# A fused LRU and mixture-of-experts layer on eight cores: the second weight group's down projections on split operands, with the recurrence's drives and the skip term moved

## The chip, the cores and the metric

The kernel runs on 8 cores of one Trainium2 chip. Each core computes 512 of the 4096 tokens with the same weights; the cores exchange nothing. The time is that of the slowest core, in microseconds of the device, as the median of several executions. Each core has TensorE (matrix products, PE in the profile, PEld its weight loads), VectorE (DVE), ScalarE (ACT), GpSimd (POOL) and SyncE (SP), each with a queue of its own that it works through in order, and 16 DMA engines.

## The reference

The input is (16, 256, 128) in float32. After a layer norm, two branches are added to it: a linear recurrent unit over the 256 positions, and a feed-forward part with a shared expert and 64 routed experts of which each token uses 8.

```python
x = L0_attn_inputs
xn = _layernorm(x)
# recurrent unit: complex state of 128, decay and rotation per channel
Bu = einsum('hd,btd->bth', (B_re + 1j*B_im) * exp(gamma_log), xn)
h_t = diag_lambda * h_(t-1) + Bu_t
lru = einsum('bth,dh->btd', h, C_re + 1j*C_im).real + xn * D_skip
# feed-forward: shared expert of width 176, 64 routed experts of width 88
rw = _route(xn, gate_w, gate_bias)        # (tokens, 64), 8 of them not zero
expert_out = vmap(lambda g, u, d: silu(xn @ g.T) * (xn @ u.T) @ d.T)(Wg, Wu, Wd)
ffn = einsum('eth,te->th', expert_out, rw) + silu(xn @ Sg.T) * (xn @ Su.T) @ Sd.T
out = x + lru + ffn
```

## The kernel before

The hidden columns of all experts are cut into 46 units of 128: units 0 and 1 are the shared expert, units 2 to 45 the routed ones, four units to a group, groups 0 to 10. Group 0 is units 2 to 5, group 1 units 6 to 9, group 2 units 10 to 13, and so on. A unit has three steps on TensorE: the gate and the up product (`gate_and_up(u)`, into a bank of PSUM each) and the down product (`down(u)`, L1046 or L990 to L992), which all units add up in the bank `p_y`. Between them stand `silu(u)` on ScalarE (L647), `up(u)` (times the routing weight, L798) and `product(u)` (L813) on VectorE.

TensorE multiplies in two ways. `three_passes` (L990 to L992) has both operands as a high part, rounded to the type fp32r, and a low part, the rest: high by high, low weight by high, high by low. A full down (L1046) multiplies the float32 operands as they are; the trace shows two records for each. Which units have a full down is in `FULL_GROUPS`, besides the two shared ones: groups 0, 1 and 10. All others need `hi(u)` on ScalarE (L659), the cast of the unit's hidden values to the high part, and a low part, the difference: `lo(u)` on GpSimd (L525), or `unit_lo(u)` on VectorE (L907) for most even units from 16 on, whose hidden values stay in the PSUM bank of their gate until then.

Weights come in blocks: block 3i is group i's gate, 3i+1 its up, 3i+2 its down weights. For groups 0 to 3 they arrive raw; ScalarE copies the high part (`block_hi`, L617), GpSimd subtracts for the low part (`block_lo`, L480). For groups 4 to 9 three steps replace this: `high_part(i)`, a DMA that GpSimd issues (L487) and that rounds on its way; `negate(i)` on ScalarE (L635); and `low_part(i)`, an accumulating DMA, issued by GpSimd (L492) after negate(i). Each such DMA carries 768 KB.

The order on each engine is written out by hand as slots, one slot for each unit: in slot u GpSimd does, in this order, the low_part and high_part of that slot (`LOW_SLOT`, `HIGH_SLOT`), lo(u), the blocks of `SLOT_OF`, and what `between` names, such as `gamma` (three small powers and sums). ScalarE does silu(u), the hi that trails it (`HI_TRAIL`: hi(u-3) up to slot 15, then hi(u-2)), `drive_out`, the blocks, `negate` (`NEGATE_SLOT`), and `recurrence`. VectorE does up(u), its `recurrence` pieces (the skip term `carry`, the scans), product(u), and unit_lo(u-1). On TensorE the downs trail the gates by `DOWN_TRAIL`; the two drives of the recurrence, `drive(0)` and `drive(1)` (three passes each into the bank `p_s`), stand behind down 6 and down 8, so TensorE's order is unit 11, down 6, drive 0, down 7, unit 12, down 8, drive 1, unit 13, down 9, unit 14, down 10, unit 15. drive(1) waits until `drive_out(0)` has copied the first drive out of `p_s`.

Hidden values, high and low parts lie in rings of six, so product(u) waits for what still reads unit u-6 (`wait_place_free`), and a gate waits until its bank is free (`wait_bank_free`): for a unit in `DVE_LO` the bank is free only after its unit_lo. From unit 16 on the gates go round four banks, so unit 30's gate follows unit 26's.

Of the kernel before, what the change touches and what calls it, by code (L numbers as in the profile page):

```python
# [17 lines left out]
F32 = mybir.dt.float32  # L18
F32R = mybir.dt.float32r
ALU = mybir.AluOpType  # L20
# [35 lines left out]
def build(nc, x_tok, x_feat, small, shared_down, lru_mats, routed, out):  # L56
# [3 lines left out]
    PG = E // NG  # L60
    R = P // E
    GROUPS, _, KINDS, GU, _ = routed.shape
    SC = shared_down.shape[1]
    SH = 48
# [5 lines left out]
    U = SC + GROUPS * GU  # L70
    W = GU * P
    BLOCKS = GROUPS * KINDS
    BANKS = 3
    RING = 6
# [4 lines left out]


    HI_TRAIL = ((16, 3), (U, 2))
    DOWN_TRAIL = ((7, 7), (10, 6), (11, 5), (15, 4), (40, 5), (U, 4))
    FULL_GROUPS = (0, 1, GROUPS - 1)
    SUMMED_GROUPS = range(4, GROUPS - 1)
    W_RING = 5
    RAW_RING = 4
# [4 lines left out]
    with ctx:  # L91
        def sb(name, shape, dt=F32):
            return ctx.enter_context(nc.sbuf_tensor(name, shape, dt))
# [4 lines left out]
        def sem(name):  # L98
            return ctx.enter_context(nc.semaphore(name))
# [40 lines left out]
        hid_parts = [sb(f"hid_{h}", [P, RING, T], F32R) for h in ("hi", "lo")]  # L140
# [81 lines left out]
        shared_hi_ready, shared_lo_ready = sem("shared_hi_ready"), sem("shared_lo_ready")  # L222
        lru_hi_ready, lru_lo_ready = sem("lru_hi_ready"), sem("lru_lo_ready")
        w_hi_ready = sem("w_hi_ready")
        first_lo_ready, w_lo_ready, lo_dve = sem("first_lo_ready"), sem("w_lo_ready"), sem("lo_dve")

        early_ready, pre_ready = sem("early_ready"), sem("pre_ready")
        g_ready, u_ready, silu_ready, up_ready, hid_ready, hi_ready, lo_ready, y_done = (
# [12 lines left out]
        def rows(u):  # L241
            return SH if u == 1 else P
# [40 lines left out]

        FULL = [u for u in range(U) if u < SC or (u - SC) // GU in FULL_GROUPS]
        SPLIT = [u for u in range(U) if u not in FULL]
        HEAD_BLOCKS = [0, 1, 3, 4, 6, 7]
        SLOT_OF = {9: 7, 10: 8, 8: 9, 11: 10, BLOCKS - 3: U - 10, BLOCKS - 2: U - 9}
        HIGH_SLOT = {5: 4, 9: 5} | {GU * i - 12: i for i in SUMMED_GROUPS[2:]}
        NEGATE_SLOT = {11: 4} | {GU * i - 6: i for i in SUMMED_GROUPS[1:]}
        LOW_SLOT = {10: 4} | {GU * i - 7: i for i in SUMMED_GROUPS[1:]}  # L290
        LATER_BLOCKS = sorted(SLOT_OF, key=SLOT_OF.get)
        BLOCK_ORDER = HEAD_BLOCKS + LATER_BLOCKS

        DVE_LO = [u for u in SPLIT if u >= FOUR_GATES and u % 2 == 0 and u not in (28, 30)]
        POOL_LO = [u for u in SPLIT if u not in DVE_LO]

        def slot_blocks(u):
            return [b for b in LATER_BLOCKS if SLOT_OF[b] == u]

# [21 lines left out]
        def wait_hi(eng, u):  # L321
            eng.wait_ge(hi_ready, SPLIT.index(u) + 1)

        def wait_lo(eng, u):
            if u in DVE_LO:
                eng.wait_ge(lo_dve, DVE_LO.index(u) + 1)
            else:
                eng.wait_ge(lo_ready, POOL_LO.index(u) + 1)

# [57 lines left out]
        def hid_place(u):  # L387

            if u < EARLY:
                return early_silus[u][0:rows(u), :]  # L390
            return banks[GATE_BANK[u]][:, :] if u in DVE_LO else hid[:, u % RING, :]
# [41 lines left out]
        def _(pool):  # L433
# [49 lines left out]
            def high_part(i):  # L483

                if i >= W_RING:
                    pool.wait_ge(y_done, last_unit(i - W_RING) + 1)
                pool.dma_start(group_parts(i, 0), group_source(i)).then_inc(high_loaded[i], 16)  # L487
# [35 lines left out]
            def lo(u):  # L523
                wait_hi(pool, u)
                pool.tensor_tensor(hid_parts[1][:, u % RING, :], hid[:, u % RING, :],  # L525
                                   hid_parts[0][:, u % RING, :].bitcast(F32), ALU.subtract).then_inc(lo_ready, 1)
# [64 lines left out]
            def state_lo_im():  # L591
                state_lo(1)

            between = {9: gamma, 15: clamp, 18: re_cos, 20: im_sin, 22: im_cos, 23: re_sin,
                       29: out_re_cos, 30: out_im_sin, 32: h_re, 33: out_re_sin, 34: out_im_cos, 36: h_im, 37: state_lo_re,
                       40: state_lo_im}
            for u in range(EARLY, U - GU):
                if u in LOW_SLOT:
                    low_part(LOW_SLOT[u])
                if u in HIGH_SLOT:  # L600
                    high_part(HIGH_SLOT[u])
                if u in POOL_LO:
                    lo(u)
# [6 lines left out]
        def _(act):  # L610
# [44 lines left out]
            def hi(u):  # L655
                wait_hid(act, u)
                if u - RING in SPLIT:
                    act.wait_ge(y_done, u - RING + 1)
                act.copy(hid_parts[0][:, u % RING, :], hid_place(u)).then_inc(hi_ready, 1)  # L659
# [52 lines left out]
            def state_hi_im():  # L712
                state_hi(1)

            recurrence = {6: weight_out, 11: angle, 13: turns, 14: whole_turns, 23: decay_table, 18: sine, 19: cosine,
                          20: drive_tables, 37: state_hi_re, 40: state_hi_im}
            DRIVE_OUT_SLOTS = [11, 13]

            def lru_hi():
                act.wait_ge(lru_loaded, 16)  # L720
# [3 lines left out]
            for u in range(U):  # L724
# [3 lines left out]
                for v in trailing(u, HI_TRAIL):  # L728
                    if v in SPLIT:
                        hi(v)  # L730
                if u in DRIVE_OUT_SLOTS:
                    drive_out(DRIVE_OUT_SLOTS.index(u))
                for b in head.get(u, []) + slot_blocks(u):
                    block_hi(b)
                if u in NEGATE_SLOT:
                    negate(NEGATE_SLOT[u])
                if u == 8:
# [5 lines left out]
        def _(dve):  # L743
# [57 lines left out]
            def weighted(u):  # L801

                dve.wait_ge(weight_T_ready, 1)
                dve.wait_ge(pre_ready, u + 1)
                dve.scalar_tensor_tensor(hid_place(u), early_silus[u], ROUTED_SCALE, p_s[:, :],
                                         ALU.mult, ALU.mult).then_inc(hid_ready, 1)
# [101 lines left out]
                                  ALU.subtract).then_inc(lo_dve, 1)  # L908


            angle, turns, less = (angles[:, k, :] for k in range(3))

            def turned(name):
# [19 lines left out]
            def carry():  # L933
# [1 line left out]
                dve.scalar_tensor_tensor(carried, x_T[:, :], col_in(D_SKIP), x_res[:, :],  # L935
                                         ALU.mult, ALU.add).then_inc(carried_ready, 1)

            recurrence = {12: [(carry,)], 15: [(turned, "less_a")], 16: [(turned, "less_b")],
                          24: [(rotated, "in_re")], 26: [(rotated, "in_im")],
                          27: [(scan, 0, 0), (scan, 0, 1)], 28: [(scan, 1, 0)], 29: [(scan, 1, 1)],  # L940
                          }
            for u in range(EARLY, U):
                up(u)
                for f, *k in recurrence.get(u, []):
                    f(*k)
                if u < U - 1:
                    product(u)
                if u - EARLY + SC < EARLY:
                    weighted(u - EARLY + SC)
                if u - 1 in DVE_LO:  # L950
                    unit_lo(u - 1)
            last_product()
# [12 lines left out]
        def _(pe):  # L965
# [99 lines left out]
            def drive(k):  # L1065

                pe.wait_ge(lru_lo_ready, 1)
                if k == 0:
                    pe.wait_ge(weight_T_ready, 1)
                    wait_hid(pe, EARLY - 1)  # L1070
                else:
                    pe.wait_ge(drive_moved, 1)
                three_passes(p_s[:, :], [w[:, 1 - k, :] for w in lru_w], x_parts, True, True).then_inc(drive_ready, 1)
# [36 lines left out]
                        (g_ready, u_ready)[kind], 1)  # L1110


            DRIVE_BEHIND = [6, 8]

            first_gate_and_up()
            for u in range(1, U):
                if u == SC:
                    first_routed()
                else:
                    gate_and_up(u)  # L1120
                for v in trailing(u, DOWN_TRAIL):
                    down(v)
                    if v in DRIVE_BEHIND:
                        drive(DRIVE_BEHIND.index(v))
            down(U - 4)
            join()
            down(U - 3)
# [57 lines left out]
```

## Time and profile before

| what | value |
|---|---|
| three runs | 115.37, 115.94, 115.99 us; median 115.94 |
| profiled execution | 115.37 us |
| its span, from the first to the last instruction | 113.6 us on core 7, the slowest; 113.1 on the fastest |
| busy: TensorE | 109.6 us, 96% of the span |
| busy: VectorE, ScalarE, GpSimd | 83.8, 69.7 and 79.8 us |
| DMA | 14.89 MB in 3895 packets |

All times in the rows are microseconds from the start of the span. The time of the execution is 1.8 us longer than the span, which holds only the instructions of the kernel. A busy TensorE is not one at its peak, since its passes overlap and their ends are modelled; the distance from one start to the next tells what a pass costs.

### The profile page before, as it was taken

The numbers are of one execution on the slowest core, as the hardware profiler recorded it, in microseconds if no ns is written. First come the engines' busy times: TensorE is split into PE (matmuls) and PEld (weight loads), VectorE is DVE, ScalarE is ACT, GpSimd is POOL, SyncE is SP. The second block draws the span as 40 slices with busy tenths as digits, with TensorE's granted clock in tenths as the row PEclk, the third lists the DMA queues.
The fourth block names the chain that finished last, engine by engine and source line by source line (L and its number), as shares of the span: only waits on it lengthen the run. The fifth ranks groups of instructions, "written<-read, shape, count | busy, mean of one in ns | idle before, by whom it ended". The sixth has DMA issues, their size and how long they took to land.

```text
span 113.6 us, 1501 instructions; the slowest of 8 cores (113.1 to 113.6 us)
## 1 busy us (share of the span) xinstructions
PE 109.6 (96%) x451; PEld 81.8 (72%) x451; DVE 83.8 (74%) x173; ACT 69.7 (61%) x122; POOL 79.8 (70%) x86
## 2 busy tenths in 40 slices
PE   5999999999999999999999999999999999999990
PEld 2478788466566688878888878788887888878760
DVE  0879993999446459595885999999696696496531
ACT  4059999375254899699678676397448755633000
POOL 4427799999753497995879982479999998742000
PEclk9999999999999999999999999999999999999998
DMA  3999991002899676996998987946900000000002
GB/s 89 170 280 281 329 303 74 0 6 39 273 322 219 100 149 188 167 200 159 219 205 247 173 175 195 227 83 87 190 6 0 0 0 0 0 0 0 0 0 92
DMA packets 3895, 14.89 MB, mean 131 GB/s; under 512 B 432, under 2 KB 1200, under 8 KB 3888
## 3 DMA queue, kind: packets, MB, share of 16 engines
q0 software_dynamic: 1728, 9.44, 38.1%
q1 hardware_dynamic: 2160, 5.37, 16.5%
q8 instruction: 3, 0.05, 0.2%
q14 instruction: 4, 0.03, 0.1%
HBM read 14.54 MB, written 0.26 MB: 130 GB/s over the span
## 4 chain that ended last, share of the span: by engine, by line
PE 96%; DVE 1%; issue 0%; DVEq 0%
PE p_y L1046 9%; PE p_u L992 9%; PE p_u L990 9%; PE p_u L991 9%; PE p_g L990 8%; PE p_g L992 8%; PE p_g L991 8%; PE p_y L991 7%; PE p_y L990 7%; PE p_y L992 6%; PE p_y L970 4%; PE p_s L992 2%; PE p_s L990 2%; PE p_s L991 2%; PE p_s L1088 1%; DVE early_up L961 1%
## 5 line engine op out<-in xcount | busy, mean ns | idle before, releaser
L525 POOL TENSOR_TENSOR hid_lo<-hid,hid_hi 128x512 fp32r<-128x512 f32 x21 | 28.5, 1390 | 11.0 <-ACT hid_hi L659 11.0
L798 DVE TENSOR_TENSOR up_w<-p_u,weight_T 128x512 f32<-128x512 f32 x41 | 28.0, 682 | 10.2 <-PE p_u L992 8.5
L647 ACT ACTIVATE p_g<-p_g 128x512 f32<-128x512 f32 x34 | 19.9, 586 | 22.7 <-PE p_g L992 22.7
L990 PE MATMUL p_u<-x_hi,w_hi 128*128 128x512 f32 x43 | 17.1, 398 | 0.0
L992 PE MATMUL p_u<-x_lo,w_hi 128*128 128x512 f32 x43 | 17.1, 397 | 0.0
L991 PE MATMUL p_u<-x_hi,w_lo 128*128 128x512 f32 x43 | 17.0, 396 | 0.0
L990 PE MATMUL p_g<-x_hi,w_hi 128*128 128x512 f32 x36 | 16.5, 458 | 0.0
L813 DVE TENSOR_TENSOR hid<-p_g,up_w 128x512 f32<-128x512 f32 x22 | 15.1, 687 | 0.6
L480 POOL TENSOR_TENSOR w_lo<-raw_w,w_hi 128x512 fp32r<-128x512 f32 x11 | 14.1, 1291 | 1.2 <-ACT w_hi L617 1.2
L992 PE MATMUL p_g<-x_lo,w_hi 128*128 128x512 f32 x36 | 14.3, 396 | 0.0
L991 PE MATMUL p_g<-x_hi,w_lo 128*128 128x512 f32 x36 | 14.2, 395 | 0.0
L907 DVE TENSOR_TENSOR hid_lo<-p_g,hid_hi 128x512 fp32r<-128x512 f32 x11 | 7.6, 689 | 8.4 <-ACT hid_hi L659 8.4
L659 ACT CAST hid_hi<-hid 128x512 fp32r<-128x512 f32 x21 | 12.7, 611 | 0.9 <-DVE hid L813 0.9
L991 PE MATMUL p_y<-hid_hi,w_lo 128*128 128x512 f32 x32 | 12.7, 397 | 0.0
L990 PE MATMUL p_y<-hid_hi,w_hi 128*128 128x512 f32 x32 | 12.6, 393 | 0.0
L992 PE MATMUL p_y<-hid_lo,w_hi 128*128 128x512 f32 x32 | 12.6, 392 | 0.0
L1046 PE MATMUL p_y<-hid,raw_w 128*128 128x512 f32 x20 | 10.0, 592 | 0.0
L992 PEld LDWEIGHTS p_u<-x_lo,w_hi 128*128 128x128 f32 x43 | 8.1, 189 | 2.0
L635 ACT ACTIVATE w_lo<-w_hi 128x1536 fp32r<-128x1536 f32 x6 | 9.0, 1494 | 0.9 <-DMA w_hi<-routed 0.9
L990 PEld LDWEIGHTS p_g<-x_hi,w_hi 128*128 128x128 f32 x36 | 6.8, 188 | 3.8 <-issue 1.2
L991 PEld LDWEIGHTS p_u<-x_hi,w_lo 128*128 128x128 f32 x43 | 8.1, 188 | 1.9
L990 PEld LDWEIGHTS p_u<-x_hi,w_hi 128*128 128x128 f32 x43 | 8.1, 188 | 1.9
(180 smaller groups left out, 203.2 us busy)
## 6 DMA issues: line engine op xcount, KB each, us to landing
w_hi<-routed POOLq DMA_DIRECT2D x6, 768.0 KB, 7.0
w_lo<-routed POOLq DMA_DIRECT2D x6, 768.0 KB, 8.7
raw_w<-routed SPq DMA_DIRECT2D x4, 768.0 KB, 9.2
raw_w<-routed SPq DMA_DIRECT2D x3, 256.0 KB, 5.3
x_in<-x_tok SPq DMA_DIRECT2D x2, 128.0 KB, 2.3
raw_lru<-lru_mats SPq DMA_DIRECT2D x1, 256.0 KB, 8.6
x_res<-x_feat SPq DMA_DIRECT2D x1, 256.0 KB, 12.1
y_feat<-early_up SPq DMA_DIRECT2D x2, 128.0 KB, 1.9
```

The costliest lines, as they stand in the source:

```text
L480: pool.tensor_tensor(block_part(b, 1), raw_block(b), block_part(b, 0).bitcast(F32), ALU.subtract).then_inc(w_lo_ready, 1)
L525: pool.tensor_tensor(hid_parts[1][:, u % RING, :], hid[:, u % RING, :], hid_parts[0][:, u % RING, :].bitcast(F32), ALU.subtract).then_inc( ...
L635: act.activation(group_parts(i, 1), group_parts(i, 0).bitcast(F32), ACT.Copy, scale=-1.0).then_inc(negated, 1)
L647: act.activation(early_silus[u][0:rows(u), :] if u < EARLY else gate, gate, ACT.Silu).then_inc(silu_ready, 1)
L659: act.copy(hid_parts[0][:, u % RING, :], hid_place(u)).then_inc(hi_ready, 1)
L798: dve.tensor_tensor(up_w[:, u % UP_RING, :], banks[UP_BANK[u]][:, :], weight_T[:, :], ALU.mult).then_inc(up_ready, 1)
L813: dve.tensor_tensor(hid_place(u), banks[GATE_BANK[u]][:, :], up_w[:, u % UP_RING, :], ALU.mult).then_inc(hid_ready, 1)
L907: dve.tensor_tensor(hid_parts[1][:, u % RING, :], hid_place(u), hid_parts[0][:, u % RING, :].bitcast(F32), ALU.subtract).then_inc(lo_dve, 1)
L990: pe.matmul(out_, w_hi, m_hi, start=start, stop=False)
L991: pe.matmul(out_, w_lo, m_hi, start=False, stop=False)
L992: return pe.matmul(out_, w_hi, m_lo, start=False, stop=stop)
L1046: pe.matmul(p_y[:, :], full_down(u), hid_place(u), start=first, stop=last).then_inc(y_done, 1)
```

## The change

Group 1 leaves the groups with full downs. Its four units get hi(u) on ScalarE by the existing rule, and a low part on VectorE (`early_lo`): those of units 6 to 8 in slot 11, that of unit 9 in slot 12, behind the product of the slot. Its down weights, block 5, are split in slot 9 by ScalarE and GpSimd; block 8 moves to slot 10 and block 11 to slot 11. negate(4) moves from slot 11 to 12, gamma from 9 to 10, drive_out(1) from 13 to 14, and the skip term from slot 12 to slot 44. TensorE's order becomes unit 11, drive 0, unit 12, unit 13, downs 6 to 8, drive 1, unit 14, downs 9 and 10, unit 15.

```diff
-    DOWN_TRAIL = ((7, 7), (10, 6), (11, 5), (15, 4), (40, 5), (U, 4))
-    FULL_GROUPS = (0, 1, GROUPS - 1)
+    DOWN_TRAIL = ((7, 7), (10, 6), (11, 5), (12, 6), (13, 7), (14, 5), (15, 4), (40, 5), (U, 4))
+    FULL_GROUPS = (0, GROUPS - 1)
...
-        SLOT_OF = {9: 7, 10: 8, 8: 9, 11: 10, BLOCKS - 3: U - 10, BLOCKS - 2: U - 9}
+        SLOT_OF = {9: 7, 10: 8, 5: 9, 8: 10, 11: 11, BLOCKS - 3: U - 10, BLOCKS - 2: U - 9}
...
-        NEGATE_SLOT = {11: 4} | {GU * i - 6: i for i in SUMMED_GROUPS[1:]}
+        NEGATE_SLOT = {12: 4} | {GU * i - 6: i for i in SUMMED_GROUPS[1:]}
...
-        POOL_LO = [u for u in SPLIT if u not in DVE_LO]
+        DVE_EARLY_LO = [SC + GU + k for k in range(GU)]
+        POOL_LO = [u for u in SPLIT if u not in DVE_LO + DVE_EARLY_LO]
...
+            elif u in DVE_EARLY_LO:
+                eng.wait_ge(early_lo_ready, DVE_EARLY_LO.index(u) + 1)
...
-            between = {9: gamma, 15: clamp, 18: re_cos, 20: im_sin, 22: im_cos, 23: re_sin,
+            between = {10: gamma, 15: clamp, 18: re_cos, 20: im_sin, 22: im_cos, 23: re_sin,
...
-            DRIVE_OUT_SLOTS = [11, 13]
+            DRIVE_OUT_SLOTS = [11, 14]
...
+            def early_lo(u):
+                wait_hi(dve, u)
+                dve.tensor_tensor(hid_parts[1][:, u % RING, :], hid_place(u), hid_parts[0][:, u % RING, :].bitcast(F32),
+                                  ALU.subtract).then_inc(early_lo_ready, 1)
...
-            recurrence = {12: [(carry,)], 15: [(turned, "less_a")], 16: [(turned, "less_b")],
+            recurrence = {44: [(carry,)], 15: [(turned, "less_a")], 16: [(turned, "less_b")],
...
+                for v in {11: DVE_EARLY_LO[:3], 12: DVE_EARLY_LO[3:]}.get(u, []):
+                    early_lo(v)
...
-            DRIVE_BEHIND = [6, 8]
+            DRIVE_UNITS = [11, 13]
...
                 for v in trailing(u, DOWN_TRAIL):
                     down(v)
-                    if v in DRIVE_BEHIND:
-                        drive(DRIVE_BEHIND.index(v))
+                if u in DRIVE_UNITS:
+                    drive(DRIVE_UNITS.index(u))
```

## Rows read from the trace of the kernel before

**Rows 1.** The page's chain that ended last, its shares of the span by engine.

```profile
PE 96%; DVE 1%; issue 0%; DVEq 0%
```

**Rows 2.** Timeline of TensorE on core 7, units 11 to 15: start, duration, engine, line.

```profile
29.67 0.39 PE L991 MATMUL p_g<-x_hi,w_lo 128*128 128x512 f32 x1
...
40.84 0.39 PE L991 MATMUL p_g<-x_hi,w_lo 128*128 128x512 f32 x1
```

**Rows 3.** The same timeline, the first gate passes of units 16 and 30.

```profile
42.00 0.39 PE L990 MATMUL p_g<-x_hi,w_hi 128*128 128x512 f32 x1
...
71.41 0.42 PE L990 MATMUL p_g<-x_hi,w_hi 128*128 128x512 f32 x1
```

**Rows 4.** The page's groups: count, busy us, mean ns of one, idle before.

```profile
L1046 PE MATMUL p_y<-hid,raw_w 128*128 128x512 f32 x20 | 10.0, 592 | 0.0
```

**Rows 5.** Timeline of ScalarE on core 7; in brackets the idle time before, and its releaser.

```profile
30.34 0.58 ACT L647 ACTIVATE p_g<-p_g 128x512 f32<-128x512 f32 x1 [2.02 <-PE p_g L992]
32.61 0.59 ACT L641 COPY lru<-p_s 128x512 f32<-128x512 f32 x1 [1.69 <-PE p_s L992]
33.09 1.49 ACT L635 ACTIVATE w_lo<-w_hi 128x1536 fp32r<-128x1536 f32 x1
34.48 0.50 ACT L685 ACTIVATE angles<-time_t,cols 128x256 f32<-128x256 f32 x1
...
37.62 0.61 ACT L659 CAST hid_hi<-hid 128x512 fp32r<-128x512 f32 x1
...
57.54 1.50 ACT L635 ACTIVATE w_lo<-w_hi 128x1536 fp32r<-128x1536 f32 x1 [0.95 <-DMA w_hi<-routed]
```

**Rows 6.** Timeline of GpSimd on core 7.

```profile
30.52 1.29 POOL L480 TENSOR_TENSOR w_lo<-raw_w,w_hi 128x512 fp32r<-128x512 f32 x1
31.77 0.19 POOL L471 TENSOR_SCALAR cols<-cols 128x1 f32<-128x1 f32 x1
...
32.37 0.58 POOL L475 TENSOR_TENSOR cols<-cols 128x1 f32<-128x1 f32 x1
34.89 0.94 POOL L492 DMA_DIRECT2D w_lo<-routed  x1 [1.94 <-ACT w_lo L635]
38.33 1.29 POOL L525 TENSOR_TENSOR hid_lo<-hid,hid_hi 128x512 fp32r<-128x512 f32 x1 [2.50 <-ACT hid_hi L659]
...
43.31 1.30 POOL L525 TENSOR_TENSOR hid_lo<-hid,hid_hi 128x512 fp32r<-128x512 f32 x1 [0.63 <-ACT hid_hi L659]
...
49.32 0.85 POOL L487 DMA_DIRECT2D w_hi<-routed  x1
```

**Rows 7.** Timeline of VectorE on core 7.

```profile
31.87 0.69 DVE L813 TENSOR_TENSOR hid<-p_g,up_w 128x512 f32<-128x512 f32 x1
...
35.57 0.74 DVE L935 SCALAR_TENSOR_TENSOR early_up<-x_T,small_in,x_res 128x512 f32<-128x512 f32 x1
...
61.50 0.69 DVE L907 TENSOR_TENSOR hid_lo<-p_g,hid_hi 128x512 fp32r<-128x512 f32 x1 [1.20 <-ACT hid_hi L659]
...
70.53 0.68 DVE L907 TENSOR_TENSOR hid_lo<-p_g,hid_hi 128x512 fp32r<-128x512 f32 x1
...
71.73 1.50 DVE L930 TENSOR_TENSOR_SCAN lru<-decay,lru 128x256 f32<-128x256 f32 x1
...
74.33 0.67 DVE L930 TENSOR_TENSOR_SCAN lru<-decay,lru 128x256 f32<-128x256 f32 x1
...
105.31 0.69 DVE L798 TENSOR_TENSOR up_w<-p_u,weight_T 128x512 f32<-128x512 f32 x1 [0.68 <-PE p_u L992]
```

**Rows 8.** DMA issues on core 7, low_part(4), then high_part(7): KB, us from issue to landing.

```profile
w_lo<-routed POOLq DMA_DIRECT2D x1, 768.0 KB, 8.8
...
w_hi<-routed POOLq DMA_DIRECT2D x1, 768.0 KB, 8.2
```

**Rows 9.** DMA issues on core 3, high_part(5), then high_part(7).

```profile
w_hi<-routed POOLq DMA_DIRECT2D x1, 768.0 KB, 9.0
...
w_hi<-routed POOLq DMA_DIRECT2D x1, 768.0 KB, 7.1
```

More of the change, by code:

```diff
@@ L224, in build @@
         w_hi_ready = sem("w_hi_ready")
-        first_lo_ready, w_lo_ready, lo_dve = sem("first_lo_ready"), sem("w_lo_ready"), sem("lo_dve")
+        first_lo_ready, w_lo_ready, lo_dve, early_lo_ready = (
+            sem(s) for s in ("first_lo_ready", "w_lo_ready", "lo_dve", "early_lo_ready"))
         early_ready, pre_ready = sem("early_ready"), sem("pre_ready")
```

## The prediction, written before the changed kernel ran

> **What bounds the kernel now.** I read the chain that ended last first, then the timeline of each engine through units 9 to 30, then the landings of single DMAs. The chain is TensorE, 96% of it [rows 1]: its passes stand one behind the other from the warm-up to the last sum. So only two things move the end: fewer pass times on TensorE, or a place where TensorE would have to wait. The pass time comes from the longest even stretch: unit 16's gate starts at 42.00, unit 30's at 71.41 [rows 3], and between them are 14 units of 9 passes (gate 3, up 3, one split down 3): 29.41 / 126 = 0.2334 us. A record's own 0.40 us is longer because passes overlap; I count starts.
>
> The reader is to see a second thing in the same timeline. At 71.41 TensorE starts unit 30's gate with a record of 0.42 us instead of 0.40 [rows 3]. That gate writes bank 0 and waits for lo(26), which VectorE ended at 70.53 + 0.68 = 71.21 [rows 7]. TensorE is met there with no slack at all: if it comes earlier and VectorE does not, it waits. Where does VectorE's time come from? Its lo(22) at 61.50 waited 1.20 us for ScalarE's high part, and ScalarE's negate(7) at 57.54 waited 0.95 us for the DMA of high(7) [rows 5, 7]. GpSimd issued that at 49.32 [rows 6] and it took 8.2 us [rows 8]: 57.52. So a chain DMA, ScalarE, VectorE, TensorE leads from high(7)'s landing to unit 30, 71.41 - 57.54 = 13.87 us long.
>
> **TensorE's part: four downs.** From unit 11's second gate pass (29.67) to unit 15's (40.84) are 11.17 us [rows 2]. In it are 4 full downs (units 6 to 9) and 33 single passes (four units, two drives, one split down), 33 x 0.2334 = 7.70. The full downs cost 3.47 / 4 = 0.87 us each. As high and low parts each is three passes, 0.70. After the change the stretch is 45 passes, 10.50 us: 0.67 us saved. The new order of drives and downs adds no pass. The Trainium skill, FP8 and Floating Point Precision, section TensorE Precision Notes, says that true fp32 takes four passes through the array; by it, as an estimate, a full down were 0.93 us and the saving 0.93. The starts here show 0.87, and I use them. The bounds of this term: nothing, if the records' durations were the cost (two of 592 ns for a full down [rows 4], three of 0.40 for a split one), and 0.67 by starts. I take 0.67, as the starts are what the next pass sees.
>
> **ScalarE's part.** Added are the high parts hi(6) to hi(9) and block 5's high copy, five casts of 0.61 us [rows 5] in slots 9 to 12; drive_out(1) goes to slot 14, negate(4) to slot 12. Slots 9 and 10 are covered: before silu(11) at 30.34 ScalarE stood idle 2.02 us; uncovered they would be 0.5 us each, since an instruction of 0.6 us is followed after some 0.5 (32.61 to 33.09). From slot 11 on they are not covered. Drive 0 now follows unit 11: 29.67 + 5 x 0.2334 = 30.84, its last pass starts 31.31 and ends 0.40 later, so drive_out(0) starts at 31.74 in place of 32.61. Behind it: block 11's copy 32.22, angle 32.73, silu(12) 33.13 (0.40 after angle's start), hi(9) 33.63, negate(4) 34.13 to 35.62. Before it ran 33.09 to 34.58 [rows 5]: it is 1.04 us later. Then silu(13) 35.52 and hi(10) 36.02 to 36.63.
>
> **GpSimd's part, which decides.** Its queue is in order. low_part(4) waits for negate(4) and started 0.31 us after it (34.58 to 34.89 [rows 6]); now 35.93. Behind it in slot 10 is lo(10), free at 36.73 (hi(10) plus 0.10, as 38.23 to 38.33 before): 1.6 us earlier. But two more things now stand in this queue behind lo(10). Block 8's low part ran at 30.52 and gamma ended at 32.37 + 0.58 = 32.95, both in front of the wait [rows 6], where they cost nothing; now block 5 has that place, and block 8 and gamma come after lo(10). With 1.25 us from one subtraction's start to the next instruction's (30.52 to 31.77): lo(10) 36.73, block 8 37.98 to 39.27, gamma 39.23 to 40.37 (as 31.77 to 32.95, less an overlap), lo(11) 40.37, block 11 41.62, high(6) 42.87, lo(12) 43.47. Before, lo(12) started at 43.31 after a wait of 0.63 us [rows 6]. So GpSimd, which had 0.63 spare, has none and is 0.16 us later, and the same sequence as before then follows without a gap to high(7): 49.48.
>
> Two prices follow. First, down(10) needs block 8's low part. It started four passes ahead of 40.84 [rows 2], at 39.91, and would start at 39.24 without waits; block 8 ends at 39.27, and TensorE follows such an end after 0.20 (71.21 to 71.41): 39.47. TensorE waits 0.23 and 0.44 of the saving is left. Second, high(7) lands at 49.48 + 8.2 = 57.68, 0.16 later than before, and the chain of 13.87 us gives unit 30 its gate at 71.57, while TensorE would be there at 71.41 - 0.44 = 70.97. It waits 0.60, and all is lost. One thing gives a little back: the scan of 1.50 us at 71.73 stands beside one of 0.67 at 74.33 [rows 7], the longer with a GpSimd subtraction in flight; scans inside the chain wait likewise, and if GpSimd's lo(25) goes out up to 0.2 earlier behind ScalarE the chain shortens by so much. Sum: between -0.05 and +0.16; I take +0.1.
>
> **VectorE's part, at nothing.** early_lo(6) to (8) follow product(11) (31.87 [rows 7]) at 32.47, 33.07 and 33.67; then up(12) 34.27, product(12), which needs up's result, 34.98, early_lo(9) 35.58 to 36.27. TensorE wants them at 34.34 (29.44 + 21 passes) for unit 6, 35.04, 35.74 and, for unit 9, 38.53. The cover is 0.7 us or more for each. The skip term, 0.74 us at 35.57, goes to slot 44, where VectorE waits 0.68 for TensorE ahead of up(45) [rows 7]; uncovered it would be 0.1 to 0.74 in the last unit. Both its inputs and those of early_lo are in SBUF. The Trainium skill, SBUF — State Buffer, section Who interferes with whom, has a VectorE instruction with two SBUF inputs and a GpSimd instruction that reads SBUF exclude each other for the whole instruction; the 1.50 us scan agrees with that. I place them by rows: early_lo(6) to (8) fall into GpSimd's wait from 31.81 to 35.93, and early_lo(9) ends 0.4 before lo(10) starts, so the cost is nothing.
>
> The DMAs: low(4) goes out at 35.93 and, with 8.8 us [rows 8], lands at 44.73; unit 18 wants it at 42.00 + 18 passes = 46.20, now 45.76. One us of cover. negate(5) now runs from 39.5, and high(5), issued as before at about 29.92 behind down 5, is there at 38.9 even with 9.0 us [rows 9].
>
> **The rivals.**
> (a) Faster: the saving is kept. It needs high(7) to land by 57.54 - 0.44 = 57.10 on every core, 7.6 us after 49.48. Core 3 shows 7.1 [rows 9], core 7 8.2, and the slowest of eight counts. Then TensorE alone decides: 0.44 less with the wait at down(10), 0.67 less if block 8 is in time.
> (b) Slower: high(7) lands late. high(6), just ahead of lo(12), is issued 0.79 us later (the 0.16 and the 0.63 of wait gone), low(5) and high(7) only 0.16: three transfers of 768 KB closer together. If high(7) takes 9.0 us, as high(5) did on core 3 [rows 9], it lands at 58.48 and the end moves by 0.94. It decides from a landing of 58.12 on. The rule on SBUF inputs leads to the same place: were early_lo(9) 0.4 us later, lo(10) would wait for it up to 0.69, and high(7) with it.
> (c) The change does not save on TensorE (the lower bound above). Then no wait at down(10), and high(7) alone moves the end by 0.16.
>
> **How the numbers follow.** The profiled execution took 115.37 us with a span of 113.6 on core 7; the median of the three runs is 115.94, so 0.57 above it. What moves inside the span moves both. Likeliest: +0.1, 115.5 on the profiled execution's scale, 116.0 on the median's. Chances: the saving is spent again (-0.3 to +0.5) 0.50; (a) 0.25, 115.3 to 115.5; (b) 0.20, 116.5 to 116.9; (c) 0.05, 116.1. Half a per cent, about what a measurement here can tell from no change, is 0.58 us. Of (a) a good half lies beyond it: faster 0.17. All of (b) and a trace of (c): slower 0.22. The rest, 0.61, is the same. The range takes in (a) and most of (b): 115.3 to 116.8; the likeliest case's own is 115.6 to 116.4.
>
> **What the changed profile would show.** TensorE: 10.5 us from unit 11's second gate pass to unit 15's, plus a wait of about 0.2 at down(10) put down to GpSimd's block low part. GpSimd: block 8 and gamma behind lo(10), no wait before lo(12), high(7) at about 49.5. ScalarE: negate(7) waiting some 1.5 us for the DMA. TensorE: half a us of wait at unit 30's gate for lo(26). I am wrong if GpSimd's queue reaches high(7) well before 49.3, if the DMA lands it in 7 us on all cores, or if TensorE stands still at another place between units 11 and 18.

## The result

The changed kernel takes 119.97 us (119.83 to 120.45), the kernel before 115.94 in the same comparison; the ratio is 1.0375 [1.0339, 1.041]: slower by 4.0 us. The forecast was 116.0 with a range of 115.3 to 116.8, so the time lies outside the range, on the side of rival (b), and not by its mechanism. Ratios here leave out executions in which one die ran at a lower clock, and those over 1.5% above the fastest of the same kernel, such as run 13's profiled one (119.25 us).

The profiled execution took 119.97 us with a span of 117.4, 2.57 above it; before it was 115.37 with 113.6, 1.77 above it. The two profiled executions lie 4.6 us apart: 3.8 us inside the span and 0.8 outside it.

The first view is the chain that ended last, of the changed kernel: shares of the span by engine.

```profile
PE 76%; issue 6%; DVE 5%; POOL 4%; ACT 3%; DMA 3%; SPq 0%; DVEq 0%
```

TensorE's 96% [rows 1] have become 76. In order of time the chain runs over other engines in the first 6 us, from 31.9 to 39.7 us (ahead of down(10)) and from 42.3 to 52.7 (ahead of unit 20's gate). TensorE's own timeline shows the last two, on core 2 (start, duration; the bracket is the idle time ahead of the row and who ended it).

```profile
39.14 0.39 PE L1003 MATMUL p_y<-hid_lo,w_hi 128*128 128x512 f32 x1
39.65 0.50 PE L1001 MATMUL p_y<-hid_hi,w_hi 128*128 128x512 f32 x1
39.99 0.40 PE L1002 MATMUL p_y<-hid_hi,w_lo 128*128 128x512 f32 x1
...
52.73 0.49 PE L1001 MATMUL p_g<-x_hi,w_hi 128*128 128x512 f32 x1 [2.24 <-DVE hid_lo L911]
...
54.07 0.63 PE L1002 MATMUL p_u<-x_hi,w_lo 128*128 128x512 f32 x1
54.49 0.63 PE L1003 MATMUL p_u<-x_lo,w_hi 128*128 128x512 f32 x1
```

The first row is the last pass of down(9), the next two are the first passes of down(10): starts 0.51 and 0.34 apart instead of 0.23, 0.38 us of wait. The fourth is the first pass of unit 20's gate, 2.24 us late, behind VectorE's lo(16). Behind that wait the starts are 0.42 to 0.43 apart instead of 0.23: the granted clock was 0.51, the lower of its two levels, from 53.3 to 56.6 us (0.985 over the whole span on six of eight cores), and the stretch from unit 20's gate to unit 22's takes 5.84 us instead of 4.20. On cores 5 and 6, where the mean clock stayed at 1.0, it takes 4.31 and 4.29. Summed by gates, against core 7 before: unit 11's second pass to unit 15's -0.29, unit 16 to unit 20 +2.46, unit 20 to unit 22 +1.64; what stands ahead of unit 11 and behind unit 22 cancels to within 0.1: +3.8, the span's difference.

Who made lo(16) late? Here are VectorE's rows on core 2 at the two angle instructions, `less_a` and `less_b` (L925; L916 before). They stand in slots 15 and 16, subtract whole turns from the angle, and have both inputs in SBUF; the change does not touch them.

```profile
42.76 0.78 DVE L925 SCALAR_TENSOR_TENSOR angles<-angles 128x256 f32<-128x256 f32 x1
...
44.67 5.49 DVE L925 SCALAR_TENSOR_TENSOR angles<-angles 128x256 f32<-128x256 f32 x1
50.08 0.69 DVE L817 TENSOR_TENSOR p_g<-p_g,up_w 128x512 f32<-128x512 f32 x1
```

`less_b` took 5.49 us (5.48 or 5.49 on all eight cores); before, on core 7, the two rows were these:

```profile
42.91 0.42 DVE L916 SCALAR_TENSOR_TENSOR angles<-angles 128x256 f32<-128x256 f32 x1
...
44.44 0.45 DVE L916 SCALAR_TENSOR_TENSOR angles<-angles 128x256 f32<-128x256 f32 x1
```

In the changed kernel product(16), ScalarE's hi(16) and lo(16) queue behind the long row. GpSimd's rows on the same core in the same stretch:

```profile
43.21 0.65 POOL L491 DMA_DIRECT2D w_hi<-routed  x1
43.87 1.32 POOL L529 TENSOR_TENSOR hid_lo<-hid,hid_hi 128x512 fp32r<-128x512 f32 x1
45.12 0.94 POOL L496 DMA_DIRECT2D w_lo<-routed  x1
45.76 4.11 POOL L529 TENSOR_TENSOR hid_lo<-hid,hid_hi 128x512 fp32r<-128x512 f32 x3
50.25 0.40 POOL L535 TENSOR_SCALAR angles<-angles 128x256 f32<-128x256 f32 x1 [0.39 <-DVE angles L925]
50.60 0.62 POOL L491 DMA_DIRECT2D w_hi<-routed  x1
```

high(6), lo(12), low(5), lo(13) to lo(15) follow each other without a gap. `less_b` asked at 44.67, within lo(12), and ended at 50.16, 0.29 after lo(15): GpSimd kept VectorE out for the whole run, and then waited for it itself (0.39 us ahead of the clamp). Before, 0.63 us of wait stood between high(6) and lo(12) [rows 6], and `less_b` at 44.44, within lo(12) too, took 0.45 us and was through at 44.89, 0.28 after lo(12).

### The profile page after: what moved, and what is told of

Its sections match the earlier page's. It is cut to its first block, busy times and chain, and to the rows that moved or that the text cites. A ratio compares the mean times of both kernels' runs of the same rounds, so it can differ in the third digit from the quotient of the medians.

```text
span 117.4 us, 1523 instructions; the slowest of 8 cores (115.7 to 117.4 us)
## 1 busy us (share of the span) xinstructions
PE 110.7 (94%) x455; PEld 83.0 (71%) x455; DVE 91.9 (78%) x177; ACT 72.4 (62%) x127; POOL 81.0 (69%) x87
## 4 chain that ended last, share of the span: by engine, by line
PE 76%; issue 6%; DVE 5%; POOL 4%; ACT 3%; DMA 3%; SPq 0%; DVEq 0%
PE p_u L1003 7%; PE p_u L1001 7%; PE p_u L1002 7%; PE p_g L1001 7%; PE p_g L1003 7%; PE p_g L1002 6%; PE p_y L1057 6%; PE p_y L1001 6%; PE p_y L1002 6%; PE p_y L1003 6%; DMA x_in<-x_tok 3%; PE p_s L1003 2%; PE p_s L1001 2%; PE p_s L1002 2%; DVE angles L925 1%
## 5 line engine op out<-in xcount | busy, mean ns | idle before, releaser
L1001 PE MATMUL p_g<-x_hi,w_hi 128*128 128x512 f32 x36 | 15.9, 440 | 2.2 <-DVE hid_lo L911 2.2
L484 POOL TENSOR_TENSOR w_lo<-raw_w,w_hi 128x512 fp32r<-128x512 f32 x12 | 15.5, 1303 | 1.1 <-ACT w_hi L621 1.1
L663 ACT CAST hid_hi<-hid 128x512 fp32r<-128x512 f32 x25 | 15.2, 611 | 0.9 <-DVE hid L817 0.9
L1001 PE MATMUL p_y<-hid_hi,w_hi 128*128 128x512 f32 x36 | 14.6, 405 | 0.1
L1002 PE MATMUL p_y<-hid_hi,w_lo 128*128 128x512 f32 x36 | 14.5, 403 | 0.0
L1003 PE MATMUL p_y<-hid_lo,w_hi 128*128 128x512 f32 x36 | 14.3, 398 | 0.0
L496 POOL DMA_DIRECT2D w_lo<-routed x6 | 5.4, 900 | 6.6 <-ACT w_lo L639 6.5
```

The lines of the kernel that those rows point to most:

```text
L484: pool.tensor_tensor(block_part(b, 1), raw_block(b), block_part(b, 0).bitcast(F32), ALU.subtract).then_inc(w_lo_ready, 1)
L1001: pe.matmul(out_, w_hi, m_hi, start=start, stop=False)
L1002: pe.matmul(out_, w_lo, m_hi, start=False, stop=False)
L1003: return pe.matmul(out_, w_hi, m_lo, start=False, stop=stop)
```

## The experiments

**1. Is it the two SBUF inputs, or the place?** The first runs take `less_b`'s second SBUF input away (1), move gamma back (2), move `less_b` one slot later in the kernel before (3), and measure such an instruction by itself (4). The first edit, on the changed kernel (ScalarE, VectorE, and the wait of whoever writes the bank `p_s` next):

```diff
-  act.activation(angles[:, 1, :], angles[:, 1, :], ACT.Copy, bias=-ROUND).then_inc(angle_step, 1)
+  act.wait_ge(drive_moved, 2)
+  act.activation(p_s[:, 0:SEQ], angles[:, 1, :], ACT.Copy, bias=-ROUND).then_inc(angle_step, 1)
...
-  dve.scalar_tensor_tensor(less, turns, first, other, ALU.mult, ALU.add).then_inc(angle_step, 1)
+  dve.scalar_tensor_tensor(less, p_s[:, 0:SEQ], first, other, ALU.mult, ALU.add).then_inc(angle_step, 1)
...
+  eng.wait_ge(angle_step, ANGLE.index("less_b") + 1)
```

> The changed kernel, with one input of less_a and less_b (the whole turns) written by ScalarE into the bank p_s, which is free between drive_out(1) and unit 19's gate; nothing is left out. Theory P (shut out by GpSimd: less_b has two inputs in SBUF, and GpSimd's subtractions lo(12) to lo(15) read SBUF one behind the other): with one input in PSUM less_b takes 0.4 to 0.5 us in place of 5.49, TensorE does not wait 2.24 us at unit 20's gate and keeps its clock, and the time falls to 115.2 to 116.3 us. Theory Q (less_b is only where something else becomes visible: a semaphore, or TensorE's new order of drives and downs): where the operand lies makes no difference, less_b stays at some 5 us and the time at 119.5 to 120.5.

117.7 us, ratio 1.0172 [1.0107, 1.0238]: above theory P's 115.2 to 116.3. With its turns in PSUM, `less_b` takes 0.41 us beside the same run of GpSimd, and unit 20's gate does not wait. The first row is VectorE's on core 3, the next two fences ScalarE's and TensorE's there.

```profile
44.32 0.41 DVE L927 SCALAR_TENSOR_TENSOR angles<-p_s,angles 128x256 f32<-128x256 f32 x1
```

```profile
50.21 1.49 ACT L640 ACTIVATE w_lo<-w_hi 128x1536 fp32r<-128x1536 f32 x1 [2.15 <-DMA w_hi<-routed]
```

```profile
55.61 0.47 PE L1003 MATMUL p_g<-x_hi,w_hi 128*128 128x512 f32 x1 [0.88 <-DVE hid_lo L913]
```

Part of what is left of the loss is a second wait that the shut-out had hidden: negate(6) waits 2.15 us for high(6), which GpSimd issues about 1.1 us later than before (43.23 on core 3, 42.08 on core 7 before); hi(18) and lo(18) queue behind it, and unit 22's gate is 0.88 us late. Cores 1, 3, 5 and 6 show this; the others have spans of 112.8 to 113.4. Core 5, the longest at 116.7, had lost another 2.2 us before unit 11's gate (31.45 us; 29.20 on core 3), at a granted clock of 0.59 from 8 to 12 us; no run looks into that.

The second edit, on the changed kernel, puts GpSimd's gamma columns back ahead of its wait for negate(4):

```diff
-  between = {10: gamma, 15: clamp, 18: re_cos, 20: im_sin, 22: im_cos, 23: re_sin,
+  between = {9: gamma, 15: clamp, 18: re_cos, 20: im_sin, 22: im_cos, 23: re_sin,
```

> The changed kernel with gamma back in GpSimd's slot 9, nothing else. Theory P: GpSimd's run of subtractions ends about 1.1 us earlier (lo(15) at some 48.8 in place of 49.9), less_b is still asked for inside that run, and its end follows the run's end: 4 to 4.5 us long in place of 5.49, TensorE's wait at unit 20 about 1.2 in place of 2.24, time 117 to 119 depending on whether the clock still falls. Theory Q: the end of less_b does not follow GpSimd, time 119.5 to 120.5.

Ratio 1.0186 [1.015, 1.0223]. The run of GpSimd starts 1 us earlier and so ends earlier; `less_b` is shut out to its end again, 3.56 us on core 2 where theory P had 4 to 4.5. Unit 20's gate waits 1.08 us there, and the clock stays at 1.0.

```profile
43.07 1.48 DVE L925 SCALAR_TENSOR_TENSOR angles<-angles 128x256 f32<-128x256 f32 x1
...
45.67 3.56 DVE L925 SCALAR_TENSOR_TENSOR angles<-angles 128x256 f32<-128x256 f32 x1
```

The third edit is on the kernel before:

```diff
-  15: [(turned, "less_a")], 16: [(turned, "less_b")],
+  15: [(turned, "less_a")], 17: [(turned, "less_b")],
```

> The kernel before, with less_b one slot later (17 in place of 16), nothing else. There less_b took 0.45 us because it was asked for 0.17 us ahead of lo(12)'s end. In slot 17 it is asked for at about 46.5, in the middle of GpSimd's lo(13) to lo(15), 45.2 to 49.3. Theory P: it ends only with that run, some 2.8 us long; product(17) and lo(16) behind it come at 49.4 and 50.0, unit 20's gate waits 0.3 to 0.5 us, and the time rises by 0.3 to 1.0. Theory Q: 0.45 us as before and no change within 0.2.

Ratio 1.008 [1.0024, 1.0136]. The kernel before has the same trap one slot on: 3.15 us on core 2, to the end of lo(15). GpSimd's rows there, and VectorE's:

```profile
43.59 1.29 POOL L525 TENSOR_TENSOR hid_lo<-hid,hid_hi 128x512 fp32r<-128x512 f32 x1 [0.63 <-ACT hid_hi L659]
44.84 0.89 POOL L492 DMA_DIRECT2D w_lo<-routed  x1
45.47 4.08 POOL L525 TENSOR_TENSOR hid_lo<-hid,hid_hi 128x512 fp32r<-128x512 f32 x3
```

```profile
46.69 3.15 DVE L916 SCALAR_TENSOR_TENSOR angles<-angles 128x256 f32<-128x256 f32 x1
```

The probe is a program of its own: GpSimd subtracts 128x512 in runs (T), with a DMA issue between some (D, or A accumulating), and VectorE asks once in each.

> Measures the disputed thing alone; it leaves the whole computation out and copies an input to the output. Twelve probes: GpSimd starts a row of 128x512 subtractions of two SBUF inputs, and VectorE is given one 128x256 instruction with two inputs some 0.5 to 1.2 us later. Theory P in its strict form: the instruction waits until the last subtraction of four that are ready (5 us), alone or with one input in PSUM it takes 0.3 to 0.5. In a weaker form it gets in at each end of a subtraction, at most 1.3 us. A DMA issue, a wait for a semaphore or three small instructions between the first and the second subtraction show where VectorE can get in; the strict form has it get in only where GpSimd has nothing ready. Theory Q: 0.3 to 0.5 us in all twelve.

Alone 0.43 us, with one input in PSUM 0.42, beside four subtractions in a row 1.36 and never more: it got in at the end of the first subtraction. So two SBUF inputs are needed, but "out until the run ends" is not general; something in the kernel's sequence was missing here.

**2. What in the sequence?** A version that also gives GpSimd its early order back (5), a second probe (6), and `less_b` one slot earlier (7).

The first comes on top of run 1 and of the edit of run 2:

```diff
-  SLOT_OF = {9: 7, 10: 8, 5: 9, 8: 10, 11: 11, BLOCKS - 3: U - 10, BLOCKS - 2: U - 9}
+  SLOT_OF = {9: 7, 10: 8, 5: 9, 8: 9, 11: 11, BLOCKS - 3: U - 10, BLOCKS - 2: U - 9}
```

> The changed kernel with three more edits: the whole turns are written by ScalarE to PSUM, so that VectorE's two angle instructions have one SBUF input each; and GpSimd's low part of block 8 and its gamma columns stand in slot 9 again, ahead of its wait for ScalarE's negate of group 4. My theory: the changed kernel's loss is the shut-out of less_b and what follows it, and after that is taken away the late issue of high(6) behind lo(10), block 8 and gamma. Then high(6) goes out at 41.0 to 42.0 instead of 43.2, negate(6) waits under 0.5 us for it, unit 21's gate to unit 22's is 2.1 us on every core, down(10) has no wait (unit 11's second gate pass to unit 15's 10.5 to 10.6 us) and the time is 0.2 to 0.6 us below the kernel before (ratio 0.995 to 0.998). Rival, the prediction's chain by high(7) at unit 30: a wait of 0.4 to 0.6 us at unit 30's gate takes the saving back, the ratio is 0.999 to 1.002. Second rival, that the split downs and the new order cost something of themselves: ratio 1.005 or more.

Ratio 1.0043 [1.0022, 1.0064]. TensorE goes from unit 11's gate to unit 15's in 10.89 us on core 0, before in 11.56 on core 7: the 0.67 us are there, without a wait at down(10). Units 26 to 30 take 8.40 as before: no wait at unit 30's gate. All spans are 112.6 to 113.1. And yet the time is not below the kernel before: it lies 2.6 us above the longest span (115.72 over 113.1). High(6) went out at 41.67, and negate(6) still waited 1.21 us for it on core 1.

> Leaves the whole computation out: only GpSimd's 128x512 subtractions with one VectorE instruction of 128x256 placed among them. Now the VectorE instruction asks 0.5 us (one row), 1.5, 2.0 and 3.1 us after the first of four subtractions starts, also with a DMA issue behind the second one, with a satisfied wait ahead of each subtraction, with an input that is also its output, and right behind another VectorE instruction with a PSUM input. If it is shut out to the end of a run once the run is past its first subtraction, it takes 3.6, 3.1 and 2.0 us when asked at 1.5, 2.0 and 3.1. If it gets in at every hand-over, 1.3, 0.8 and 1.0 us, under 1.4 us everywhere. If writing over its own input makes the difference, only those rows are long (4 us or more). With an input in PSUM 0.4 us.

All under 1.3 us, also asked in the second and third subtraction, with input and output the same, or right behind another VectorE instruction.

The third run of this set changes one line of the changed kernel:

```diff
-  15: [(turned, "less_a")], 16: [(turned, "less_b")],
+  15: [(turned, "less_a"), (turned, "less_b")],
```

> The changed kernel with less_b right behind less_a in slot 15, one slot earlier; both its inputs stay in SBUF. If the loss hangs on where less_b asks, beside GpSimd's run from lo(12) on, it now asks at about 43.5 while GpSimd issues high(6) and lo(12) has not begun, takes 0.4 to 1.0 us, unit 20's gate does not wait, and the ratio to the kernel before is 1.005 to 1.02, as with the turns in PSUM. If two SBUF inputs are enough whatever the place, it takes 1.7 us or more (to the end of lo(12) at the least), and the ratio stays at 1.03 or more.

Ratio 1.0602 [1.0576, 1.0628]. The first theory misses; the second's bounds hold, though it does not say why `less_b` is out for so long. VectorE's row for both instructions, core 3, and GpSimd's rows there:

```profile
42.91 6.08 DVE L925 SCALAR_TENSOR_TENSOR angles<-angles 128x256 f32<-128x256 f32 x2
```

```profile
43.36 0.65 POOL L491 DMA_DIRECT2D w_hi<-routed  x1
...
45.90 2.80 POOL L529 TENSOR_TENSOR hid_lo<-hid,hid_hi 128x512 fp32r<-128x512 f32 x2
50.33 1.28 POOL L529 TENSOR_TENSOR hid_lo<-hid,hid_hi 128x512 fp32r<-128x512 f32 x1 [1.63 <-ACT hid_hi L663]
```

`less_b` was next in line while GpSimd issued high(6) (`less_a` ended at 43.54 in the changed kernel), and was let in only when GpSimd, at the end of lo(14), had to wait for ScalarE. No request in the probes so far had come behind a DMA issue.

**3. The third probe, and the time outside the span.**

> Leaves the whole computation out, as the second probe. In the kernels less_b was let in at no hand-over from one subtraction to the next behind a DMA issue, in the probes so far at the first, but none of those asked behind a DMA issue, asked twice in one run, or had waits and semaphore counts on each subtraction. Here: one request in the second subtraction behind a DMA issue (plain or accumulating), one in the subtraction between two issues (as less_b in the changed kernel), two requests 1.2 us apart (as less_a and less_b), and the same with two satisfied waits and a count on each subtraction. If the DMA issue is what shuts VectorE out, the rows asked behind one take to the end of the run: 2 to 4 us. If it is the first grant in a run, only the second of two requests is long. If it is the semaphores, all rows of the second half are long. If everything is under 1.4 us, what shuts less_b out in the kernel is not in GpSimd's sequence alone and stays open.

Here are, on core 3, GpSimd's rows of two of its runs, and then VectorE's rows of four.

```profile
29.77 2.50 POOL L90 TENSOR_TENSOR p_low<-a_in,b_in 128x512 fp32r<-128x512 f32 x2 [2.21 <-ACT timer L125]
32.20 0.58 POOL L95 DMA_DIRECT2D big<-routed  x1
32.80 1.28 POOL L90 TENSOR_TENSOR p_low<-a_in,b_in 128x512 fp32r<-128x512 f32 x1
34.01 0.92 POOL L97 DMA_DIRECT2D sums<-routed  x1
34.64 4.01 POOL L90 TENSOR_TENSOR p_low<-a_in,b_in 128x512 fp32r<-128x512 f32 x3
...
69.88 5.12 POOL L102 TENSOR_TENSOR p_low<-a_in,b_in 128x512 fp32r<-128x512 f32 x4 [4.58 <-ACT timer L125]
```

```profile
15.62 4.50 DVE L145 SCALAR_TENSOR_TENSOR d_out<-a_in,b_in 128x256 f32<-128x256 f32 x1 [2.96 <-ACT timer L127]
23.08 4.78 DVE L145 SCALAR_TENSOR_TENSOR d_out<-a_in,b_in 128x256 f32<-128x256 f32 x1 [2.96 <-ACT timer L127]
33.37 5.58 DVE L145 SCALAR_TENSOR_TENSOR d_out<-a_in,b_in 128x256 f32<-128x256 f32 x1 [5.51 <-ACT timer L127]
...
71.39 1.26 DVE L145 SCALAR_TENSOR_TENSOR d_out<-a_in,b_in 128x256 f32<-128x256 f32 x1 [5.80 <-ACT timer L127]
```

The row at 33.37 repeats `less_b`: asked in the subtraction between two DMA issues, it was let in 0.3 us after the run's end (34.64 + 4.01 = 38.65; 38.95). Behind a plain issue alone (15.62) and an accumulating one alone (23.08) it is the same, with or without waits and counts on each subtraction. Without a DMA issue ahead of the request, 1.26 us (71.39), though each subtraction there has two satisfied waits. Over all runs of this probe on core 3, the nine requests behind an issue took 3.30 to 6.63 us, the others 0.55 to 1.51. So, in the probe: once GpSimd has issued a DMA and goes on without a pause, a VectorE instruction with two SBUF inputs stays out until GpSimd next pauses.

The rule fits run 3: the pause comes ahead of low(5)'s issue and the request behind it, and `less_b` is out. Two requests in the kernel do not fit it by their rows. In run 2 `less_a` asked behind high(6)'s issue and got in at the end of lo(12), after 1.48 us. There lo(12) started 0.09 us after ScalarE's hi(12) had ended (42.77 and 42.86): perhaps a pause too short for the rows, which is an inference. The other is in run 13, below.

The other two runs go after the 0.8 us outside the span: the version of run 5 with the new semaphore taken out (9, the first two lines; its changed waits and declarations are left out here), and the kernel before with one more semaphore (10).

```diff
-  ALU.subtract).then_inc(early_lo_ready, 1)
+  ALU.subtract).then_inc(lo_dve, 1)
...
-  pool.memset(minus_half[:, :], -0.5)
+  pool.memset(minus_half[:, :], -0.5).then_inc(spare, 1)
```

> The version with the turns in PSUM and the early order, without the change's new semaphore: the early low parts count on lo_dve, which VectorE steps anyway. In that version all cores' spans were 0.6 us shorter than before (113.1 at most, before 113.7), but the time lay 2.6 to 3.1 us above the longest span, in the kernel before 1.8, in the changed kernel too 2.6 to 3.0. If the semaphore is what costs the 0.8 us outside the span, the time is 1.8 us above it, 114.9 to 115.2, ratio 0.993 to 0.997. If it is something else (the number or place of instructions), it stays 2.6 or more above and the ratio at 1.002 to 1.006.

> The kernel before with one semaphore more, which GpSimd steps at its second memset and nobody waits for. If a semaphore of itself costs 0.8 us outside the span, the time is 2.6 us or more above the longest span, ratio 1.006 to 1.008; else 1.8 us, ratio 0.999 to 1.001.

Not the semaphore: the first stays 2.3 to 3.0 us above its longest span in most executions (ratio 1.0064 [1.002, 1.0107]), the second 1.8 (115.41 and 115.49 us).

**4. Two causes put in, and taken out.** In the DMA records of queue 8, the fetches of instruction code, 16 KB each, the kernel before has three per core, at about 26, 58 and 83 us. The changed kernel has a fourth on four of its cores, 1.7 us after the last instruction (core 1: 118.9 after a span of 117.2, 1.04 us long). It has eight TensorE instructions more: four products and their weight loads.

Run 11 makes the program of the kernel before longer by ten; `warm_halves` makes each product of 512 columns as two of 256:

```diff
-  warm(WARM_UP - 2)
+  warm(WARM_UP - 7)
+  warm_halves(5)
```

> The kernel before with five of TensorE's warm-up products of 512 columns each made as two of 256: five products, ten instructions more, the same columns. The change itself puts eight instructions more into TensorE's program (four products and their weight loads). Theory: the 0.8 us that the changed kernel has outside its longest span (2.6 to 3.0 us above it instead of 1.8) are a further fetch of instruction code of 16 KB, which the records of the changed kernel's cores show 1.4 us after the last instruction and those of the kernel before never: TensorE's program has become just too long. Then this kernel, too, lies 2.4 to 3.1 us above its longest span and the ratio is 1.006 to 1.01. Rival: the 0.8 us come from something else in the change; then 1.8 us above the span and a ratio of 0.999 to 1.002.

Ratio 1.0139 [1.0088, 1.0189]; three of four executions lie 2.60 to 3.03 us above the longest span, and three cores show the fourth fetch, 1.2 to 2.3 us after their last instruction. The longer program alone brings the 0.8 us. The fourth execution, the profiled one, is longer for another reason, below; its longest core, 3, has no fourth fetch, and its time lies 1.93 above that core's span. In run 1 the longest core, 5, has the fetch (at 117.8, 1.1 us after its last instruction), and the time lies only 1.83 above its span. So that the program's length brings the 0.8 us is shown; that the fetch itself is this time is not.

Run 12 makes that of run 9 shorter by ten; `zeros_f` is float32 and shares the memory of `zeros` (the lines that make it are left out here):

```diff
-  warm(WARM_UP - 2)
+  for _ in range(2):
+      pe.matmul(p_y[:, :], zeros_f[:, 0:P], zeros_f[:, :], start=True, stop=True)
+  warm(1)
...
-  warm(3)
+  warm(2)
```

> The version with the turns in PSUM, the early order and no new semaphore, with a TensorE program of ten instructions less: eight warm-up products are made as two of type fp32, and one is dropped. By the theory of the further code fetch the time lies 1.8 us above the longest span (113.1 to 113.9 in the version with the longer program): 114.9 to 115.7, ratio to the kernel before 0.992 to 1.000, likeliest 0.995. Rival: it stays 2.3 to 3.1 above the span, ratio 1.002 or more.

115.31 us, ratio 0.9967 [0.9937, 0.9996], 1.76 to 1.86 above the longest span in all six executions and no fourth fetch on any core. That is 0.4 us below the kernel before, with the interval's upper end just under 1. Apart from the length, its warm-up has two float32 products in place of others, and run 9's semaphore is out.

Run 13 is the changed kernel with one wait more on GpSimd:

```diff
+  if u == 12:
+      wait_hi(pool, 14)
   if u in POOL_LO:
       lo(u)
```

> The changed kernel with one more wait: GpSimd's lo(12) waits for ScalarE's high part of unit 14, which ends at about 44.4, so that GpSimd pauses for some 0.5 us between its issue of high(6) and lo(12), as it did by itself in the kernel before (0.63 us). less_b keeps its slot and both its SBUF inputs. Theory from the third probe: behind a DMA issue GpSimd's subtractions shut VectorE out until GpSimd pauses. Then less_b gets in before or right behind lo(12), takes 0.4 to 1.4 us instead of 5.49, unit 20's gate waits less than 0.5 us instead of 2.24, TensorE's clock stays at its higher level, and the ratio is 1.01 to 1.025 though GpSimd comes 0.5 us later. Rival: the place beside the run of lo(13) to lo(15) alone decides; then less_b takes 5 us or more and the ratio stays at 1.035 or more.

Ratio 1.0166 [1.0122, 1.021]. Nothing is moved and no input changed; a wait is added, the ratio falls from 1.0375 to 1.0166, and unit 20's gate does not wait (core 0). GpSimd's rows on core 4, then VectorE's:

```profile
44.13 0.65 POOL L491 DMA_DIRECT2D w_hi<-routed  x1
45.39 1.27 POOL L529 TENSOR_TENSOR hid_lo<-hid,hid_hi 128x512 fp32r<-128x512 f32 x1 [0.62 <-ACT hid_hi L665]
```

```profile
45.58 1.36 DVE L927 SCALAR_TENSOR_TENSOR angles<-angles 128x256 f32<-128x256 f32 x1
...
64.57 3.17 DVE L933 TENSOR_TENSOR lru<-lru 128x512 f32<-128x512 f32 x1
```

`less_b`, 1.36 us, gets in behind lo(12). The last row is the same trap at another place: the rotation `in_re`, behind low(7)'s issue. On core 3, where GpSimd paused 0.37 us ahead of the next lo, it took 0.68; on core 1 it took 1.91, let in at the end of one subtraction without a pause in GpSimd's rows, the second request that the rule does not cover (core 3, then core 1):

```profile
62.46 0.68 DVE L933 TENSOR_TENSOR lru<-lru 128x512 f32<-128x512 f32 x1
```

```profile
63.31 1.91 DVE L933 TENSOR_TENSOR lru<-lru 128x512 f32<-128x512 f32 x1
```

On cores 0, 2, 4 and 7 of this run, units 26 to 30 took 10.9 to 11.1 us instead of 8.4; on cores 1, 3, 5, 6 between 8.4 and 9.5. Core 3 of run 11, the kernel before with a longer warm-up, shows it too: `in_re` 3.15 us, a span of 116.4 beside 113.0 to 113.8.

## Why the prediction was wrong

**The step that failed** is "VectorE's part, at nothing". It placed by rows the VectorE instructions that the change adds or moves, and those hold: early_lo(6) to (8) start at 32.61, predicted 32.47, and early_lo(9) takes 0.68 at 35.74; the skip term costs nothing in slot 44. It did not place the ones that stay. `less_a` and `less_b` stood in [rows 6]'s stretch, and the prediction itself said what would happen to GpSimd there: "GpSimd, which had 0.63 spare, has none". It took that pause for slack in a queue. The pause was what let VectorE in. Its price was 5.49 us on VectorE, 2.24 of wait on TensorE and 1.6 of lower clock.

The Trainium skill, SBUF — State Buffer, section Summary: rules for kernel authors, says that of a VectorE instruction with two SBUF inputs and a GpSimd instruction that reads SBUF the second to issue blocks until the first is through. The probes without a DMA issue ahead agree (1.51 us at most, about one subtraction). The row of 5.49 does not: it was out over four subtractions and an issue, and the measurement decides.

**TensorE's saving** held: 0.67 us predicted, 0.67 measured by gates where nothing waits (run 5); the lower bound, "nothing", was not needed. **The wait at down(10)** was 0.38, predicted 0.23: block 8's low part ended at 39.60, predicted 39.27, and the pass behind the wait also started 0.1 late.

**GpSimd's order** came as predicted, 0.2 to 0.4 us later at each step: lo(10) 36.91 for 36.73, high(6) 43.21 for 42.87, lo(12) 43.87 for 43.47. High(7) was issued at 50.60, predicted 49.48, because the clamp ahead of it waits for `less_b`. **The chain to unit 30's gate** did not show in the changed kernel, since TensorE itself was 3.8 us later. Run 5 does not try it, as high(7) goes out at about 48.3 there. The nearest trial is run 1 on cores 0, 2, 4 and 7: high(7) was issued at 49.35 to 49.91, about as predicted, and unit 30's gate did not wait (8.40 us from unit 26's). The term that was too large there is the transfer, 8.2 us: on core 0 negate(7) started at 56.84, 6.9 us after the issue. The wait came by another transfer: high(6), issued 1.1 us later, is what held ScalarE's negate and unit 22 in run 1. High(6)'s delay was seen ("0.79 us later") and used only for the crowding of rival (b).

**"Adds no pass"** was right of the order and left out the program's length. The split downs add four products, and with them came a fourth code fetch on four cores and 0.8 us outside every span, in no view that the prediction read. The Trainium skill, Runtime: NRT & Kernel Launch, section Instruction fetch mechanics, says that code comes in blocks of 256 instructions and that crossing into the next is mostly hidden. Beside the first three fetches here TensorE's rows show no wait; with the fourth, behind the last instruction, the time is 0.8 us longer, though no run shows that the fetch itself costs it.

By steps, the ratio goes 1.0375, 1.0172 (the second SBUF input gone), 1.0043 (the early order), 0.9967 (the shorter program, with run 9's semaphore out), each against the kernel before in its own comparison. Of 0.67 us saved about 0.4 arrive (0.33% of 115.9). On cores 1 and 3 of the last version negate(6) waits 1.25 and 1.44 us for high(6), and unit 22's gate comes 0.2 to 0.4 us late, where the slowest core decides.

**Open:** why a DMA issue makes GpSimd hold VectorE out, why two requests behind an issue got in early (run 2, and core 1 of run 13), why the fourth fetch is recorded on some cores only, and whether it is the 0.8 us.

## What to carry to other kernels

When a change closes a gap in GpSimd's queue, list every VectorE instruction with two SBUF inputs from there to GpSimd's next pause, moved or not, and price it to that pause if a DMA issue stands ahead of it. Giving it one PSUM input, or GpSimd a wait, cost less than the stall here (runs 1 and 13). Compare the time with the longest span as well as the spans: what lies between them can change with the length of a program.

## What was not expected of the hardware

- An instruction of 0.43 us took 3.30 to 6.63 us in a probe when a DMA issue stood ahead of it in GpSimd's run (nine requests); without one, 1.51 at most.
- After a wait of 2.24 us TensorE's granted clock was 0.51 for 3.3 us (core 2; six of eight cores show a fall), which cost 1.6 us more; after waits of 0.88 and 1.08 us (runs 1 and 2, cores 3 and 2) it stayed at 1.0.
- Ten TensorE instructions more, with the same columns, put the time of the kernel before 0.8 to 1.2 us further above its longest span, in three of four executions.
